# The second mixture in parts of four and two chunks, a ring of five, and the last collection moved into the next program

### What does this kernel compute?

```python
# layer 2: mixture, x = layernorm(h)
for e in range(NS):                       # 2 shared experts
    shared = shared + _swiglu_ffn(x, sWg[e], sWu[e], sWd[e])
probs = jax.nn.softmax(x @ Wr, axis=-1)   # 64 experts
top_w, top_i = jax.lax.top_k(probs, 6)
top_w = top_w / jnp.sum(top_w, axis=-1, keepdims=True)
...
for e in range(E):
    routed = routed + _swiglu_ffn(x, Wg[e], Wu[e], Wd[e]) * gate[:, e:e + 1]
h = h + (shared + routed + x)
# layer 3: attention, x = layernorm(h); hidden size 512
q = gelu_tanh(x @ Wq1 + bq1) @ Wq2 + bq2
k = gelu_tanh(x @ Wk1 + bk1) @ Wk2 + bk2
v = gelu_tanh(gelu_tanh(x @ Wv1 + bv1) @ Wv2 + bv2)
```

### Which lines change?

The two parts have four and two chunks: 39 x 4 = 156 and 28 x 4 = 112 blocks, together 268 blocks or 67 groups, rounded to a group and no longer to the ring. The ring has five buffers. The larger part's collection (16 tiles of 120 tokens) stands behind the smaller part's 28 groups. The smaller part's collection (8 tiles) leaves the mixture: the layer norm and the projections are split at chunk 4, and the collection runs beside the projections of the first four chunks. The sum over the six one-hot rows, one strided reduction, becomes three additions.

```diff
-PARTS2 = 3
-RING2 = 4
+CUT2 = (4, 2)
+PARTS2 = len(CUT2)
+RING2 = 5
 def part_blocks(E):
-    group = RING2 * GROUP2
-    return -(-((NTOK // PARTS2) * TOP2 + (P - 1) * E) // (P * group)) * group
+    return [-(-(chunks * LC * TOP2 + (P - 1) * E) // (P * GROUP2)) * GROUP2 for chunks in CUT2]
...
+class Collected:
+    def __init__(self, c):
+        self.GOT = 6
...
+        self.tiles = range(QT * sum(CUT2[:-1]), NTT)
...
+    def fetch(self, pool, rows):
+        for at, j in enumerate(self.tiles):
+            if at >= self.GOT:
+                pool.wait_ge(self.mixed, at - self.GOT + 2)
+            for t in range(TOP2):
+                pool.indirect_dma_start(out=self.got[at % self.GOT][:, t, :], out_offset=None, in_=self.source,
+                                        in_offset=bass.IndirectOffsetOnAxis(ap=self.slot_back[:, j, t:t + 1], axis=0),
+                                        bounds_check=rows - 1, oob_is_err=False).then_inc(self.fetched[at % self.GOT], 16)
+    def mixes(self, dve, at):        # as mixes(j) of the mixture
+    def turn_back(self, pe, k, at):  # as turn_back(j)
+    def add(self, dve, k, i):        # as add(i)
...
# mixture, which tiles of the part before are due behind group n
-            h, at = n // GROUPS - 1, n % GROUPS
-            due = lambda j: min(GROUPS - 1, ((j + 1) * GROUPS) // NTP)
-            return [h * NTP + j for j in range(NTP) if due(j) == at]
+            last = len(groups(h)) - 1
+            due = lambda j: min(last, ((j - tile0[h - 1] + 1) * (last + 1)) // len(tiles(h - 1)))
+            return [j for j in tiles(h - 1) if due(j) == n - group0[h]]
# mixture, loads on SyncE
-                sp.wait_ge(scattered[h], 16 * NTP * TOP)
-                if h == 0:
-                    for r in range(RING):
-                        load(0, 0, r, True)
-                with sp.Fori(1 if h == 0 else 0, GROUPS // RING) as turn:
-                    for r in range(RING):
-                        load(h, turn, r, False)
+                sp.wait_ge(scattered[h], 16 * len(tiles(h)) * TOP)
+                for n in groups(h):
+                    load(n)
# mixture, one-hot sum
-                dve.tensor_reduce(both[h % 2][:, mine, :], oh[h % 2][:, mine, :, :].rearrange("p q t e -> p q e t"), AX_X, ALU.add)
+                dve.tensor_tensor(half_oh[:], ones[:, :, 0:TOP // 2, :], ones[:, :, TOP // 2:TOP, :], ALU.add)
+                dve.tensor_tensor(both[h % 2][:, mine, :], half_oh[:, :, 0, :], half_oh[:, :, 1, :], ALU.add)
+                dve.tensor_tensor(both[h % 2][:, mine, :], both[h % 2][:, mine, :], half_oh[:, :, 2, :], ALU.add)
...
# mixture, VectorE's end
-            for j in range(NTT - NTP, NTT):
-                mixes(j)
-                if j % QT == 0 and j > NTT - NTP:
-                    add(j // QT - 1)
-            add(NLC - 1)
# projections: steps unrolled, n = 0 .. 11 for the first four chunks
+            due = lambda at: PER + 1 + (at * (2 * PER)) // BACK
...
+                    for at in range(BACK):
+                        if due(at) == n:
+                            last.turn_back(pe, k, at)
...
 def self_attention_mlp(...)
-        yield from mlp_projection(nc, k, "qkv3", [...], k.n)
+        cut = last.tiles[0] // QT
+        layernorm(nc, k, "ln7a", k.h, k.n, ahead=loads, chunks=(0, cut))
+        mlp_projection(nc, k, "qkv3a", jobs, tiles, k.n, (0, cut), last, rows)
+        layernorm(nc, k, "ln7b", k.h, k.n, chunks=(cut, NLC))
+        mlp_projection(nc, k, "qkv3b", jobs, tiles, k.n, (cut, NLC))
         attention(nc, k, "att3", q, km, v, k.r, True, onto=k.h)
```

More of the change, by code:

```diff
@@ L205, in behind, with layernorm @@
         pass
-def layernorm(nc, k, name, src, dst, gamma=None, beta=None, onto=None, ahead=()):
+def layernorm(nc, k, name, src, dst, gamma=None, beta=None, onto=None, ahead=(), chunks=(0, NLC)):
     AHEAD = 2
+    lo, count = chunks[0], chunks[1] - chunks[0]
     with Core(nc, name) as c:
@@ L237, in centre @@
             def centre(i):
-                pe.matmul(xc[:, i, 0:LC], k.centre[:], src[:, ts(i, LC)], start=True, stop=True).then_inc(centred, 1)
+                pe.matmul(xc[:, i, 0:LC], k.centre[:], src[:, ts(lo + i, LC)], start=True, stop=True).then_inc(centred, 1)
             def variance(i):
@@ L247, in _ @@
                 centre(i)
-            for i in range(NLC):
-                if i + AHEAD < NLC:
+            for i in range(count):
+                if i + AHEAD < count:
                     centre(i + AHEAD)
@@ L270, in add @@
                     dve.wait_ge(normed, i + 2)
-                    dve.tensor_tensor(onto[:, ts(i, LC)], onto[:, ts(i, LC)], dst[:, ts(i, LC)], ALU.add)
-            for i in range(NLC):
+                    dve.tensor_tensor(onto[:, ts(lo + i, LC)], onto[:, ts(lo + i, LC)], dst[:, ts(lo + i, LC)], ALU.add)
+            for i in range(count):
                 scale(i)
@@ L276, in _ @@
                     add(i - 1)
-            add(NLC - 1)
+            add(count - 1)
         @block.scalar
@@ L292, in shift @@
                 act.wait_ge(scaled, i + 2)
-                act.activation(dst[:, ts(i, LC)], part[i % 2][:], ACT.Identity, bias=gb[:, 1:2]).then_inc(normed, 1)
+                act.activation(dst[:, ts(lo + i, LC)], part[i % 2][:], ACT.Identity, bias=gb[:, 1:2]).then_inc(normed, 1)
             square(0)
             square(1)
-            for i in range(NLC):
+            for i in range(count):
                 p = i % 2
@@ L875, in _, with mlp_weights, mlp_projection @@
             turn_result(PAIRS - 1)
-def mlp_projection(nc, k, name, jobs, src):
+def mlp_weights(c, jobs):
     HID = jobs[0][1].shape[1] // P
-    with Core(nc, name) as c:
[L882 to L886, removed]
+    w1, w2 = c.sb("w1", [P, len(jobs), HID, P]), c.sb("w2", [P, len(jobs), HID, P])
+    b1, b2 = c.sb("b1", [P, len(jobs), HID]), c.sb("b2", [P, len(jobs)])
+    loads = [pair for j, (_, W1, B1, W2, B2, _) in enumerate(jobs) for pair in (
+        (w1[:, j, :, :].rearrange("d f m -> d (f m)"), W1), (w2[:, j, :, :], W2.rearrange("(f p) d -> p f d", p=P)),
+        (b1[:, j, :], B1.rearrange("(f p) -> p f", p=P)), (b2[:, j:j + 1], B2.rearrange("(d o) -> d o", o=1)))]
+    return (w1, w2, b1, b2), loads
+def mlp_projection(nc, k, name, jobs, weights, src, chunks, last=None, rows=0):
+    w1, w2, b1, b2 = weights
+    HID = w1.shape[2]
+    STEPS = [(j, i) for j in range(len(jobs)) for i in range(*chunks)]
+    PER = chunks[1] - chunks[0]
+    with Core(nc, name) as c:
         hid = [c.sb(f"hid{f}", [P, LC]) for f in range(HID)]
@@ L890, in mlp_projection, with _ @@
         hid_done, hid_ready, out_done, out_read = (c.sem(n) for n in ("hid_done", "hid_ready", "out_done", "out_read"))
+        if last is not None:
+            last.stage(c, rows[0])
+            BACK = len(last.tiles)
+            due = lambda at: PER + 1 + (at * (2 * PER)) // BACK
         block = c.block()
+        if last is not None:
+            @block.gpsimd
+            def _(pool):
+                last.fetch(pool, rows[1])
         @block.tensor
         def _(pe):
[L895 to L905, removed]
-                    pe.wait_ge(out_read, n + 1)
[L907 to L910, removed]
@@ new lines, in _ @@
+            for n, (j, i) in enumerate(STEPS):
+                for f in range(HID):
+                    if f >= 2:
+                        pe.wait_ge(hid_ready, HID * n + f)
+                    elif n >= 1:
+                        pe.wait_ge(hid_ready, HID * n + 1)
+                    pe.matmul(hid_ps[f % 2][:, 0:LC], w1[:, j, f, :], src[:, ts(i, LC)], start=True,
+                              stop=True).then_inc(hid_done, 1)
+                if n >= 1:
+                    pe.wait_ge(out_read, n + 1)
+                for f in range(HID):
+                    pe.wait_ge(hid_ready, HID * n + f + 2)
+                    mm = pe.matmul(out_ps[:, 0:LC], w2[:, j, f, :], hid[f][:], start=(f == 0), stop=(f == HID - 1))
+                mm.then_inc(out_done, 1)
+                if last is not None:
+                    for at in range(BACK):
+                        if due(at) == n:
+                            last.turn_back(pe, k, at)
@@ L912, in _ @@
+            if last is not None:
+                for at in range(BACK):
+                    if due(at) >= len(STEPS):
+                        last.turn_back(pe, k, at)
         @block.scalar
@@ L915, in _ @@
             act.drain()
[L916 to L920, removed]
-                        act.wait_ge(out_done, n + 1)
[L922 to L927, removed]
+            for n, (j, i) in enumerate(STEPS):
+                dst, outer = jobs[j][0], jobs[j][5]
+                for f in range(HID):
+                    act.wait_ge(hid_done, HID * n + f + 2)
+                    if n >= 1:
+                        act.wait_ge(out_done, n + 1)
+                    act.activation(hid[f][:], hid_ps[f % 2][:, 0:LC], ACT.Gelu_apprx_tanh,
```

(143 more changed lines are left out.)

59 lines of the change are left out of this document (30 added, 29 removed).

### What did one profiled run look like?

How to read it: one execution, slowest core, us unless ns; L and a number is a source line. 1 busy time by engine, 2 the same in 40 slices (tenths; PEclk the granted TensorE clock), 3 DMA queues, 4 the chain that set the end, 5 groups by cost and what they waited for, 6 DMA issues and landing times. The chain is left out here.

```text
span 2455.0 us, 39279 instructions
## 1 busy us (share of the span) xinstructions
PE 1758.3 (72%) x11580; PEld 1265.5 (52%) x11580; DVE 965.1 (39%) x2563; ACT 736.7 (30%) x1825; POOL 592.1 (24%) x718
## 2 busy tenths in 40 slices
PE   3699983656995539993395568777875199896694
PEld 2455542322552439993353436777774044564683
DVE  1166655552543422224774553233443201553100
ACT  1255551036543004441022012222221054551051
POOL 0000000010100432225400677144252500220414
PEclk8699995867656559996597569989997599655596
DMA  1390000500002017772100137999995200000283
GB/s 40 120 291 8 1 2 8 194 6 5 2 2 53 21 41 219 226 229 64 27 1 7 41 101 237 295 282 316 291 317 177 57 3 0 1 2 1 65 267 85
DMA packets 291392, 252.00 MB, mean 103 GB/s; under 512 B 27907, under 2 KB 269285, under 8 KB 291160
## 3 DMA queue, kind: packets, MB, share of 16 engines
q1 hardware_dynamic: 210738, 169.55, 23.6%
q10 hardware_dynamic: 60800, 40.64, 5.4%
q0 software_dynamic: 19712, 40.01, 5.3%
HBM read 184.13 MB, written 66.87 MB: 102 GB/s over the span
## 5 line engine op out<-in xcount | busy, mean ns | idle before, releaser
L2964 PE MATMUL moe_bank<-moe_xT,moe_w 128*128 128x128 f32 x1344 | 188.7, 299 | 73.9 <-issue 57.8
L2964 PEld LDWEIGHTS moe_bank<-moe_xT,moe_w 128*128 128x128 f32 x1344 | 174.2, 210 | 84.2 <-issue 73.1
L2836 POOL DMA_INDIRECT moe_got<-slots_out,moe_slot_back x144 | 154.9, 1076 | 244.3 <-issue 167.1
L2826 POOL DMA_INDIRECT slots_in<-moe_xtok,moe_slot x144 | 149.2, 1036 | 78.4 <-issue 43.6
L3185 DVE COPY moe_xT<-moe_bank 128x512 f32<-128x512 f32 x84 | 58.0, 691 | 230.3 <-PE moe_bank L2952 230.3
L1729 PE MATMUL expert_y_ps<-expert_w,expert_hid 128*90 128x128 f32 x1024 | 122.8, 273 | 0.0
L1761 ACT ACTIVATE expert_hid<-expert_hid_ps,moe_b1T 128x180 f32<-128x180 f32 x256 | 84.3, 412 | 120.9 <-PE expert_hid_ps L1717 120.9
L3046 ACT ACTIVATE moe_act_g<-moe_bank 128x512 f32<-128x512 f32 x84 | 50.2, 597 | 227.6 <-PE moe_bank L2964 227.6
L281 ACT ACT_TABLE_LOAD x11 | 14.1, 1283 | 335.2 <-PEq L80 335.2
L1729 PEld LDWEIGHTS expert_y_ps<-expert_w,expert_hid 128*90 128x90 f32 x1024 | 113.6, 159 | 0.1
L566 POOL TENSOR_TENSOR h<-h,lstm_h1T 128x64 f32<-128x64 f32 x45 | 20.9, 464 | 340.8 <-DVE lstm_h1T L542 340.8
(11 more groups left out here) (540 smaller groups left out, 3871.7 us busy)
## 6 DMA issues: line engine op xcount, KB each, us to landing
moe_w<-in_L_ffn_W SPq DMA_DIRECT2D x252, 192.0 KB, 3.9
expert_w<-in_L_ffn_w SPq DMA_DIRECT2D x128, 256.0 KB, 3.5
slots_in<-zeros SPq DMA_DIRECT2D x1, 21504.0 KB, 78.1
moe_rows<-slots_in SPq DMA_DIRECT2D x84, 256.0 KB, 4.6
slots_out<-moe_y ACTq DMA_DIRECT2D x84, 256.0 KB
moe_w<-in_L_ffn_W ACTq DMA_DIRECT2D x84, 192.0 KB
sink_gates<-gate_rows SPq DMA_DIRECT2D x6, 1920.0 KB, 8.2
experts_w<-in_L_ffn_W SPq DMA_DIRECT2D x16, 514.0 KB
```

The source lines that it names most:

```text
L2826: pool.indirect_dma_start(out=slots_in, out_offset=bass.IndirectOffsetOnAxis(ap=slot[:, j, t:t + 1], axis=0), in_=xtok[:, j, :], in_offset ...
L2836: pool.indirect_dma_start(out=got[j % GOT][:, t, :], out_offset=None, in_=slots_out[h], in_offset=bass.IndirectOffsetOnAxis(ap=slot_back[: ...
L2964: mm = pe.matmul(up_ps[p][f][:, b * P:(b + 1) * P], w[r][:, b, f * P:(f + 1) * P], xT[p][:, b * P:(b + 1) * P], start=True, stop=True)
```

### How fast was the old version?

| what | value |
|---|---|
| time before, median of 3 (lowest to highest) | 2463.1 us (2461.75 to 2467.34) |
| profiled execution, its own time / its span | 2456.51 us / 2455.0 us |
| busy share of the span: TensorE, VectorE, ScalarE, GpSimd | 72%, 39%, 30%, 24% |
| scatters of this mixture (line 2826) | 144, mean 1036 ns |
| gathers of this mixture (line 2836) | 144, mean 1076 ns |
| first group's first instruction on TensorE / last result store | 1485.46 us / 1878.93 us |
| first instruction of the next layer norm | 1956.60 us |

### What did the forecast say?

The prediction took the DMA engines to bound the groups and summed -80 - 73 + 13 + 10 + 16 = -114 us; with 5 us taken off for groups slowed by scatters it forecast 2354 us, range 2328 to 2380.

### Faster or slower?

The edit saved 5.0% of the run time.

The changed kernel takes 2340.71 us (median of 4, 2336.33 to 2347.26), the kernel before 2462.58 us (median of 4): ratio 0.9504, 95% interval 0.9477 to 0.953, so about 122 us faster. The two profiled executions stand 109.2 us apart in their spans (2455.0 and 2345.8), because the one of before (2456.51 us) was shorter than all four timed ones and the one of after (2347.26 us) the longest of its four.

| stretch | before, us | after, us |
|---|---|---|
| start to the first group | 1485.5 | 1505.8 |
| groups, to the last store's issue | 393.4 (84) | 329.2 (67) |
| last store to the layer norm | 77.7 | 5.0 |
| layer norm to the attention | 143.5 | 148.2 |
| attention to the end | 354.8 | 357.6 |

What follows compares the result with a forecast made beforehand.

Steps and rivals of the forecast that it cites:

- the two large terms: Groups and last collection: 17 removed groups give -80 us, the collection taken off the path gives -73 us.
- The premise that the DMA engines bound all the groups: In the groups: DMA engines set the pace, at 102% to 103% of a full share with gathers beside them.
- four terms: Terms of the sum: removed groups -80 us, later group start +13, smaller part's end +10, split norm and projections +16.
- the later start: Before the groups: 96 scatters, 125 us, make them start near 1498 and not at 1485.46, 13 us later.
- the smaller part: At the mixture's end: 96 gathers, 132 us, behind 28 groups make it end some 10 us later than its groups alone.
- the split: Norm and projections: two more programs, activation tables loaded again and pipelines filled twice, 16 us by estimate.
- The 5 us that the forecast took off for groups slowed by scatters: In the groups: 5 us taken off the gain because scatters of the second part slow groups.
- the last collection: After the groups: its 77 us alone at 42 GB/s leave the path, except about 4 us of program change.
- the projections' twelve steps: In the projections: twelve steps of about 6.7 us, 81 us, have room for the collection's 48 gathers, 66 us.
- Fewer groups: In the mixture: 17 of 84 groups are removed at 4.7 us each, 80 us less.
- the first scatter: Before the groups: it waits for four chosen chunks, not two, and starts near 1366 instead of 1356.26.
- The ring of five: In the groups: the ring of five matters little while the DMA engines are full; no size given.

### Why was the prediction right?

The forecast was 2354 us, range 2328 to 2380; the kernel takes 2340.71 us. The direction was right, and so was the mechanism of the two large terms. The premise that the DMA engines bound all the groups failed in part, one gain was missing, and four terms were mis-sized. That the total still came within 14 us is in part luck, since the errors cancel: the groups gave 10 us less than forecast, the later start cost 7 us more and the smaller part 14 us more, together 31 us; against that the split cost 11 us less and 18 us of gain had been left out. Taken together the measured items come near the 109.2 us between the two profiled executions; the medians are 121.9 us apart. The 5 us that the forecast took off for groups slowed by scatters was not measured.

- **The main cause: the last collection no longer stands alone.** Forecast: 77 us come off the path except for about 4. Measured: 77.7 us between the last store and the norm became 5.0 us. With the collection put back alone, the kernel took 2404.57 us, 63.9 us more than the changed one; the 8.6 us between that and 72.7 are the price of splitting norm and projections. The 48 gathers, 66 us, fit beside the projections' twelve steps as forecast: a step takes 6.65 us at first (from one result at 1862.02 to the next at 1868.67) and 6.8 us while tiles are turned back and added, and took 6.7 us before.
- **Fewer groups, and what was given back.** Forecast: 17 groups of 4.7 us, 80 us. With 17 empty groups added back the changed kernel took 2410.65 us, so 17 groups are worth 69.9 us, 4.1 us each. Of this only 29.0 us reach the end: with three parts of two chunks and the ring of four put back, and the moved collection left, the kernel took 2369.74 us. (That kernel's 84 groups took 377.0 us, 4.5 us each: the 4.7 us of before came from loads that a loop held back, see the next point. What makes the rest of the way to 4.1 was not separated.) The difference between 69.9 and 29.0 us is given back in two places. The groups begin 24.5 us later (1505.8 against 1481.3 us in the kernel with three parts), since they wait for 96 scatters; forecast were 13 us against before, where it was 20.3, and 5 of the 7 us too few are the first scatter, forecast at 1366 and seen at 1371.31. And the smaller part takes 141 us with 96 gathers behind it, where the last part of the kernel with three parts, also 28 groups and with 48 gathers behind, took 116.6 us (1741.7 to 1858.3): 24 us more, where the forecast had 10. In the trace VectorE waits 24.5 us for gathered tiles there and TensorE 42.7 us for VectorE, against 4.4 and 3.7 us in the last part of the kernel before; no run took these waits away. Together 69.9 - 24.5 - 24 = 21 us, and 23.3 us is what the last store came earlier.
- **The missing gain.** The forecast said that the DMA engines bound the groups and left out SyncE, the engine that issues the loads. It took that from stretches with gathers, at 102% and 103%, and there it held: 314 to 316 GB/s before, 309 to 310 with the loads written out. In a stretch without gathers the DMA engines stood at 0.93 and 277 GB/s. The diff also writes SyncE's loop of loads out. That line alone, in the kernel before, brought it from 2455.79 to 2437.57 us, 18.2 us, and the same stretch to 297 GB/s. SyncE spent 0.35 us in the mean from one group's loads to the next in the loop, and 0.05 us written out. After it the premise fits: in the changed kernel, moving another of SyncE's loads to ScalarE's queue left the time at 2339.18 us, although SyncE then had 40.2 us to spare. The Trainium skill, page "Perfetto Trace Analysis", section "What "DMA-bound" means", tells the DMA engines and the issuing engine's sequencer apart as two limits; the traces agree, 277 GB/s with the issuing engine as the limit and 297 to 312 GB/s after.
- **Split norm and projections.** Forecast: 16 us by an estimate that was not worked out, for two more programs, activation tables loaded again and pipelines filled twice. Measured: from the norm to the attention 143.5 us before and 148.2 after, 4.7 us. The split itself costs 8.6 us, and two more table loads of 1.28 us each fall into it; 3.9 us come back in the projections, whose loop is written out.
- **The ring of five** was said to matter little: with a ring of four the kernel took 2341.4 us.

Put together by single undoings: 63.9 us for the collection, 29.0 us for parts and ring, 18.2 us for the written-out loads make 111.1 of 121.9 us, each good to 4 to 8 us. In the traces some 8 us more are seen: with parts and ring put back, and the sum over the one-hot rows left as three additions, the groups began 4.2 us earlier than before, and the projections gave 3.9 us. These two were not run by themselves. From the attention to the end the spans of before and after differ by 2.8 us the other way, for a reason that was not looked into.

### What carries over to other kernels?

A stretch in which one slow engine works alone (here 48 gathers, 77 us at 42 GB/s) can be laid beside a later program that leaves that engine idle, at the price of splitting that program (8.6 us). When work is cut into unequal parts, count what the larger part's end and the smaller part's length do to each other: 96 gathers at 1.38 us need 132 us, and 28 groups at 4.2 us (116.6 us with 48 gathers behind them) need less. Before transfers are called the bound, look at a stretch without gathers, and take some issuing off the engine that issues the loads: whether it waits for a buffer did not tell (from 1506 to 1690 us, 1.6 us of waits in the kernel before, where issuing was the limit, and 2.0 us in the changed one, where it was not).

### What did the runs show that had not been expected?

- SyncE's loop over the loads held the groups back: written out, 18.2 us less over 84 groups. The trace shows 0.35 us in the mean between two groups' issues in the loop and 0.05 us without. In the loop the gap at its turn, every fourth group, is about 0.4 us longer than the others, some 8 us over 20 turns; the rest, some 16 us, comes at every group. What in the loop takes this time was not tested. The Trainium skill, page "Advanced Engine Details and Errata", section "Control Flow Timing", gives a compare-and-branch about 108 ns; a turn of this loop holds four groups, so one branch a turn would be an estimated 20 x 0.108 = 2.2 us, and the trace shows more.
- The Trainium skill, page "Perfetto Trace Analysis", section "DMA Optimizations", says that balancing loads over the engines that can issue them may help when issuing is the limit. Once the loop was written out issuing was not the limit, and it gave nothing: 2339.18 against 2340.71 us, with the DMA engines at 0.98 to 0.99. With the loop in place it was not tried.
- A group of empty blocks, whose results nobody gathers, costs 4.1 us, not much less than a full one: in the changed kernel's larger part, from 1563.97 to 1607.74 us, SyncE issues a group's rows every 4.4 us. Over all 39 groups of that part it is 4.8 us each (188.4 us), its start and the scatters beside it included.
